# Queries projected turned in the first cross attention, its weight centring given to POOL as a chain of halvings, and idle products for TensorE

## The chip, the cores and the metric

The kernel runs on the 8 cores of one Trainium2 chip. Each core works on its own 8 of 64 batches and never speaks to another. The metric is the device time of the slowest core in microseconds (us).

The engines are named as in the profile: PE (TensorE, matrix products; PEld is its weight load), DVE (VectorE), ACT (ScalarE), POOL (GpSimd), and SP, whose queue issues all the DMA transfers. Each runs its own list of instructions in order, and waits for others on semaphores.

## The reference

A stack of six blocks, each added to x (64 batches x 32 tokens x 256), with a context of 64 x 257 x 256. The first block is the one that the change touches most:

```python
q = (layernorm(x) @ Wq + bq)      # 16 heads of 128
k = (ctx @ Wk + bk)               # 4 heads of 128, each shared by 4 query heads
v = (ctx @ Wv + bv)
q, k = rmsnorm(q, qn_w), rmsnorm(k, kn_w)          # over the 128 of a head
probs = softmax(q @ k.T / sqrt(128) + mask)        # 257 positions
x = x + (probs @ v) @ Wo
x = x + product_attention(layernorm(x))            # silu energies against 512 fixed keys, gated
x = x + experts(layernorm(x))                      # 8 routed (top 2) and 1 shared
x = x + cross_attention_of_layer_1(x, ctx)         # core attention in fp8 and cross attention, layer norms over heads
x = x + difference_attention(layernorm(x))
x = x + ffn(layernorm(x))
```

The layer norm over a head in layer 1 takes off a mean; the kernel takes it off the weights ahead of time: the 128 columns of each head in each row of `x1_wq` (256 x 2048) and `x1_wk` (256 x 1024) are centred, and the centred weights are stored in DRAM, from where layer 1 loads them. This is done once on each core.

## The kernel before

A core has 2 tiles (t, or i) of 128 tokens, each of 4 batches (b) of 32. The six blocks are stages: x0 (cross attention, tiles named `x_`), a0 (product attention, `a_`), e0 (experts, `e_`), c1 with x1 (`c_`, `x_`), a1 (difference attention, `a_`), f1 (`f_`). An `Era` clears its semaphores at its end, on POOL; e0 closes one, so that c1 begins after POOL's last instruction.

The order on each engine is written out by hand. In x0 the work goes in slots, one for each batch n = 0..7. In a slot PE projects the four keys (L526), DVE copies them out of PSUM with their bias (`copy_key`, L1080), ACT squares them (L820), PE adds the squares up (L534) and forms the scores of four units of 4 heads (L547). DVE scales a unit (L1099) and adds the mask and takes the minimum in one instruction (L1103), ACT takes the exponent (L834), DVE inverts the sum (L1109), ACT scales (L840), DVE transposes in blocks of 32 (`turn_probs`, L1121, and `turn_last`, L1128). The probabilities go through DRAM to come back turned (`x_probs_row`, `x_pT`; the 257th position as `x_last_row`, `x_last`), and two slots later PE weighs the context with them (L574), DVE copies that with the last position added (L1138), and PE projects the values (L582). SP issues a slot's stores and the loads in a fixed order, and after them one load of later weights.

Queries: PE projects a tile's 16 heads in four pieces of 128 x 512 (L509), DVE adds the bias, which PE had spread over the partitions (L483), ACT squares, DVE sums (L1067) and normalises (L1072), PE transposes 16 heads (L516), ACT copies (L811), POOL puts them in order by batch (L974).

Centring: a0 loads `x_staged_wq`, e0 `x_staged_wk`. DVE sums eight heads of 128 (L1534, `sum_piece`) and scales to a mean (L1536), POOL subtracts (L1541, `centre_piece`), SP stores. In a0 and e0 the weights of c1 are prepared too, on DVE (L1985 sum, L2004 upper, L2009 lower half of the split), POOL (L1992 centre) and ACT; in e0 at last POOL forms the lower halves of the output weights (L2033, `lower_out`), after ACT's upper ones (L2027, `upper_out`).

## Time and profile before

| what | value |
|---|---|
| median of 3 runs (lowest, highest) | 563.42 us (562.46, 580.3) |
| profiled execution | 563.03 us |
| its slowest core (2): span | 561.2 us |
| spans of cores 0 to 7 | 549.2, 557.9, 561.2, 555.1, 547.5, 555.2, 549.0, 556.3 us |
| median of die 0 and die 1 | 556.5 us at clock 0.924, 552.1 us at clock 0.930 |
| DMA | 66.02 MB, mean 118 GB/s |
| stages on core 2 | x0 to 174.2, a0 to 219.7, e0 to 253.0, c1 and x1 from 259.1 to 497, a1 to 531, f1 to the end |

The span runs from the first to the last instruction of core 2, and the profiled execution is 1.8 us longer than it. Clock is the mean of what was granted to TensorE, 1.0 being 2.4 GHz and 0.5 being 1.2 GHz. All numbers from the trace are of core 2.

### The profile page before, as it was taken

The numbers are of one execution on the slowest core, as the hardware profiler recorded it, in microseconds if no ns is written. First come the engines' busy times: TensorE is split into PE (matmuls) and PEld (weight loads), VectorE is DVE, ScalarE is ACT, GpSimd is POOL, SyncE is SP. The second block draws the span as 40 slices with busy tenths as digits, with TensorE's granted clock in tenths as the row PEclk, the third lists the DMA queues.
The fourth block names the chain that finished last, engine by engine and source line by source line (L and its number), as shares of the span: only waits on it lengthen the run. The fifth ranks groups of instructions, "written<-read, shape, count | busy, mean of one in ns | idle before, by whom it ended". The sixth has DMA issues, their size and how long they took to land. (4 is left out here: it accounts for less than half of the span.)

```text
span 561.2 us, 9235 instructions; the slowest of 8 cores (547.5 to 561.2 us)
## 1 busy us (share of the span) xinstructions
PE 452.6 (81%) x3192; PEld 316.1 (56%) x3192; DVE 349.8 (62%) x859; ACT 260.7 (46%) x713; POOL 101.2 (18%) x81
## 2 busy tenths in 40 slices
PE   5787978898677975992778679989999998974597
PEld 2444545665455743871557566557656775663375
DVE  1576666456343595794968957786776666448511
ACT  3655534334241772263855337653655445334230
POOL 0010010000000450376200306050100000669000
PEclk9999999999897897795989799999999999988589
DMA  6935776746803992822200253641277533000000
GB/s 151 294 96 113 152 175 165 180 85 151 185 0 131 299 314 59 279 76 77 75 1 2 85 164 109 164 138 46 98 220 203 151 113 130 1 1 4 1 0 20
DMA packets 50550, 66.02 MB, mean 118 GB/s; under 512 B 4748, under 2 KB 38212, under 8 KB 49224
## 3 DMA queue, kind: packets, MB, share of 16 engines
q1 hardware_dynamic: 50504, 65.43, 41.6%
q8 instruction: 26, 0.43, 0.3%
q14 instruction: 20, 0.16, 0.1%
HBM read 54.38 MB, written 11.04 MB: 117 GB/s over the span
## 5 line engine op out<-in xcount | busy, mean ns | idle before, releaser
L526 PE MATMUL x_Kb<-x_cT,x_wk 128*128 128x257 f32 x384 | 91.3, 387 | 15.0 <-DVE x_kT L1080 10.6
L526 PEld LDWEIGHTS x_Kb<-x_cT,x_wk 128*128 128x128 f32 x384 | 70.6, 189 | 37.9 <-issue 13.7
L574 PE MATMUL x_PC<-x_pT,x_cn 128*128 128x512 f32 x128 | 59.2, 606 | 2.9 <-DVE x_oT L1148 1.4
L834 ACT ACTIVATE x_pr<-x_pr,x_ntop 128x257 f32<-128x257 f32 x64 | 32.6, 510 | 49.6 <-DVE x_ntop L1103 32.3
L574 PEld LDWEIGHTS x_PC<-x_pT,x_cn 128*128 128x128 f32 x128 | 23.8, 192 | 30.7 <-issue 27.3
L1138 DVE SCALAR_TENSOR_TENSOR x_pcT<-x_last,x_cT,x_PC 128x512 f32<-128x512 f32 x32 | 23.7, 745 | 22.6 <-PE x_PC L574 18.5
L1080 DVE TENSOR_SCALAR x_kT<-x_Kb,x_vecs 128x257 f32<-128x257 f32 x64 | 30.4, 479 | 8.3 <-PE x_Kb L526 6.3
L820 ACT ACTIVATE x_sq<-x_Kb 128x257 f32<-128x257 f32 x64 | 24.4, 384 | 23.0 <-DVE x_kT L1080 22.1
L547 PE MATMUL x_Sb<-x_kT,x_qT 128*32 128x257 f32 (+1 forms) x512 | 34.8, 390 | 0.0
L840 ACT ACTIVATE x_pr<-x_pr,x_rps 128x257 f32<-128x257 f32 x64 | 29.5, 500 | 5.5 <-DVE x_rps L1109 5.0
L974 POOL COPY x_qT<-x_qTn 128x512 f32<-128x512 f32 x14 | 8.0, 613 | 127.2 <-DVE x_qT L1401 52.7
L1121 DVE STREAM_TRANSPOSE x_turned<-x_pr 128x256 f32<-128x256 f32 x56 | 21.4, 421 | 9.5 <-ACT x_pr L840 7.8
L1541 POOL TENSOR_TENSOR x_staged_wq<-x_staged_wq,x_staged_mean 128x1024 f32<-128x1024 f32 x4 | 7.6, 1897 | 108.1 <-DVE x_staged_mean L1536 107.9
L827 ACT ACTIVATE x_rs<-x_SSb,x_eps_h 128x257 f32<-128x257 f32 x24 | 11.4, 473 | 26.0 <-PE x_SSb L534 26.0
L547 PEld LDWEIGHTS x_Sb<-x_kT,x_qT 128*32 128x32 f32 x512 | 16.0, 111 | 12.7 <-issue 2.6
L582 PE MATMUL x_PC<-x_pcT,x_wv 128*128 128x128 f32 x128 | 18.1, 300 | 5.4 <-DVE x_pcT L1138 5.4
L582 PEld LDWEIGHTS x_PC<-x_pcT,x_wv 128*128 128x128 f32 x128 | 16.5, 209 | 9.6 <-DVE x_pcT L1138 7.1
L534 PE MATMUL x_SSb<-x_sq,x_ones 128*32 128x257 f32 x192 | 15.5, 393 | 7.5 <-ACT x_sq L820 6.6
L3321 POOL TENSOR_TENSOR f_wug<-f_raw 128x512 f32<-128x512 f32 x4 | 5.6, 1394 | 81.5 <-ACT f_raw L3315 81.5
L1091 DVE CUSTOM_DVE_ANT_0 x_pr<-x_Sb,x_rs 128x257 f32<-128x257 f32 x32 | 13.5, 422 | 9.5 <-ACT x_rs L829 8.7
L2106 POOL TENSOR_TENSOR x_wq_lower<-x_wk,x_wq_upper 128x512 fp32r<-128x512 f32 x8 | 10.2, 1302 | 45.7 <-ACT x_wk L2100 45.7
L1813 ACT ACTIVATE a_eT<-a_R 128x512 f32<-128x512 f32 x32 | 16.2, 630 | 3.1 <-PE a_R L1751 3.1
(355 smaller groups left out, 1018.7 us busy)
## 6 DMA issues: line engine op xcount, KB each, us to landing
x_probs_row<-x_turned SPq DMA_DIRECT2D x56, 128.0 KB, 2.5
x_pT<-x_probs_row SPq DMA_DIRECT2D x14, 512.0 KB, 4.0
x_cT<-in_ctxT SPq DMA_DIRECT2D x16, 257.0 KB, 7.4
x_cn<-in_ctx SPq DMA_DIRECT2D x16, 256.0 KB, 5.2
x_last<-x_last_row SPq DMA_DIRECT2D x14, 256.0 KB, 6.7
e_w<-in_e_w SPq DMA_DIRECT2D x3, 1152.0 KB, 18.3
c_staged_heads<-in_c_wqk SPq DMA_DIRECT2D x2, 1536.0 KB, 11.0
x_wq<-in_x_wq SPq DMA_DIRECT2D x4, 512.0 KB, 9.0
```

The lines of the kernel that those rows point to most:

```text
L526: m = pe.matmul(key_bank(t, j)[:, 0:SE], wk[:, c, g * HD:(g + 1) * HD], cT[:, b, c, :], start=c == 0, stop=c == HC - 1)
L534: m = pe.matmul(SSb[a * S:(a + 1) * S, 0:SE], ones[:], sq[:, (4 * y + a) % SQ, :], start=True, stop=True)
L547: m = pe.matmul(Sb[v % 2][a * S:(a + 1) * S, 0:KW], qT[:, b, J * g + j, :], kT[:, g, :], start=True, stop=True)
L574: m = pe.matmul(PC[h][:, :], cn[:, b % 2, c, h * P:(h + 1) * P], pT[:, c, :], start=c == 0, stop=c == KC - 1)
L582: m = pe.matmul(PC[0][:, g * P:(g + 1) * P], wv[:, c, g * HD:(g + 1) * HD], pcT[:, c, 0, g * P:(g + 1) * P], start=c == 0, stop=c == HC - 1)
L820: act.activation(sq[:, g % SQ, :], key_bank(t, j)[:, 0:SE] if L1 else kT[:, g, :], ACT.Square).then_inc(k_sq.sem, 1)
L834: act.activation(pr[:, v, :], pr[:, v, :], ACT.Exp, bias=ntop[:, u:u + 1], scale=1.0 if L1 else -1.0, accum_out=ps[:, u:u + 1]).then_inc(e ...
L840: act.activation(pr[:, v, :], pr[:, v, :], ACT.Copy, scale=rps[:, u:u + 1]).then_inc(pn_done.sem, 1)
L1080: dve.tensor_scalar(kT[:, g, 0:SE], key_bank(t, j)[:, 0:SE], by, None, op).then_inc(k_raw.sem, 1)
L1121: w = dve.transpose(turned[:, :, v * S:(v + 1) * S], pr[:, v, 0:LAST])
L1138: dve.scalar_tensor_tensor(pcT[:, h, b % NPC, :], last[:, b % NLAST, :], cT[:, b, h, LAST:SE], PC[h][:, :], ALU.mult, ALU.add).then_inc(pc ...
L1813: act.activation(eT[:, (EACH * k + r) % SLOTS, :], bank_of(("e", k, r))[:, :], ACT.Silu, scale=KSCALE).then_inc(act_freed, 1)
```

## The change

It has six parts.

1. x0's queries are projected turned: the weights are stationary and the tokens move, so that a head comes out as 128 features x 128 tokens (`project_queries_turned`, 8 matmuls for 4 heads). DVE adds the bias and writes them in order by batch. Nothing is transposed or copied again. The squares are summed by PE into one column per batch (`sum_query_squares`), and the factor is applied as the scalar of the scaling of the scores. The spreading of the bias is gone. The slots are written out anew for PE, ACT and DVE.
2. SP starts with the keys' weights and the first context, then the query weights; many small loads are one (`small`).
3. The centring of layer 1's weights is moved from a0 and e0 into x0, in three rounds through one buffer of 128 x 2048, all of it on POOL: seven halvings (`sum_half`) and a subtraction (`centre_half`) for each half round. SP loads 1 MB and stores 1 MB a round, behind the slot's other transfers.
4. Weights and context lie in DRAM by partition, so that a partition's part is one run of 2 to 16 KB in place of 1 to 2 KB pieces.
5. PE multiplies `ident` by itself where it would wait in a0 and a1 (`idle_products`, results not used).
6. In a0 and e0 the preparation of c1's weights comes earlier and, in part, on other engines.

The first matrix products of PE, before (L509 and L516 are the queries) and after:

```order
L494 MATMUL x_PC<-ident,x_xn 128x128 x2
L509 MATMUL x_PC<-x_wq,x_xnT 128x512 x4
L509 MATMUL x_Sb<-x_wq,x_xnT 128x512 x4
L526 MATMUL x_Kb<-x_cT,x_wk 128x257 x8
L516 MATMUL x_PC<-ident,x_qn 128x128 x8
L516 MATMUL x_Sb<-ident,x_qn 128x128 x8
L494 MATMUL x_PC<-ident,x_xn 128x128 x2
L534 MATMUL x_SSb<-x_sq,x_ones 32x257 x4
L547 MATMUL x_Sb<-x_kT,x_qT 32x257 x8
L509 MATMUL x_PC<-x_wq,x_xnT 128x512 x4
L547 MATMUL x_Sb<-x_kT,x_qT 32x257 x8
L526 MATMUL x_Kb<-x_cT,x_wk 128x257 x8
```

```order
L508 MATMUL x_PC<-ident,x_xn 128x128 x2
L553 MATMUL x_Kb<-x_cT,x_wk 128x257 x8
L524 MATMUL x_PC<-x_xnT,x_wq 128x128 x16
L537 MATMUL x_SSb<-x_ones,x_qsq 128x1 x4
L561 MATMUL x_SSb<-x_sq,x_ones 32x257 x4
L578 MATMUL x_Sb<-x_kT,x_qT 32x257 x4
L524 MATMUL x_PC<-x_xnT,x_wq 128x128 x8
L537 MATMUL x_SSb<-x_ones,x_qsq 128x1 x4
L578 MATMUL x_Sb<-x_kT,x_qT 32x257 x4
L524 MATMUL x_PC<-x_xnT,x_wq 128x128 x8
L537 MATMUL x_SSb<-x_ones,x_qsq 128x1 x4
L578 MATMUL x_Sb<-x_kT,x_qT 32x257 x4
```

The keys now come first, and the scores of the first unit stand after two of four query pieces; the other two, and a sum of squares each (L537), stand between the scores.

DVE from slot 0 into slot 1, before and after (`x_kT` the four key copies, `x_turned` and `x_last_rows` the turned probabilities on their way to DRAM):

```order
L1109 RECIPROCAL x_rps<-x_ps 128x1 x2
L1080 TENSOR_SCALAR x_kT<-x_Kb,x_bkv 128x257 x2
L1121 STREAM_TRANSPOSE x_turned<-x_pr 128x8x32 x2
L1128 STREAM_TRANSPOSE x_last_rows<-x_pr 128x128
L1080 TENSOR_SCALAR x_kT<-x_Kb,x_bkv 128x257 x2
L1067 TENSOR_REDUCE x_qss<-x_qsq 128x4 x2
L1072 TENSOR_TENSOR x_qn<-x_qn,x_qr 128x512 x2
L1099 SCALAR_TENSOR_TENSOR x_pr<-x_Sb,x_rs 128x257
L1103 ISA x_pr,x_ntop<-x_pr,x_mask 128x257
L1103 ISA x_ntop 128x1
L1099 SCALAR_TENSOR_TENSOR x_pr<-x_Sb,x_rs 128x257
```

```order
L1244 TENSOR_SCALAR x_kT<-x_Kb,x_small,x_qscale 128x257
L1275 RECIPROCAL x_rps<-x_ps 128x1
L1244 TENSOR_SCALAR x_kT<-x_Kb,x_small,x_qscale 128x257 x3
L1287 STREAM_TRANSPOSE x_turned<-x_pr 128x8x32 x2
L1294 STREAM_TRANSPOSE x_last_rows<-x_pr 128x128
L1265 SCALAR_TENSOR_TENSOR x_pr<-x_Sb,x_qr,x_rs 128x257
L1269 ISA x_pr,x_ntop<-x_pr,x_mask 128x257
L1269 ISA x_ntop 128x1
L1265 SCALAR_TENSOR_TENSOR x_pr<-x_Sb,x_qr,x_rs 128x257
L1269 ISA x_pr,x_ntop<-x_pr,x_mask 128x257
L1269 ISA x_ntop 128x1
```

The turned probabilities of the slot's second half have moved behind the fourth key copy, and the sums and products of the queries are gone.

DVE at the end of a0, before and after (L1985 and L2207 the sums of c1's weights, `a_og` the gated heads that the output projection waits for):

```order
L1985 TENSOR_REDUCE c_staged_means<-c_staged_heads 128x8
L1987 TENSOR_SCALAR c_staged_means<-c_staged_means 128x8
L1985 TENSOR_REDUCE c_staged_means<-c_staged_heads 128x8
L1987 TENSOR_SCALAR c_staged_means<-c_staged_means 128x8
L1846 SCALAR_TENSOR_TENSOR a_og<-a_O,a_gT 128x256
L2004 TENSOR_SCALAR c_wqk_upper<-c_staged_heads,c_row_scale 128x1024
L2009 SCALAR_TENSOR_TENSOR c_wqk_lower<-c_staged_heads,c_row_scale,c_wqk_upper 128x1024
L1846 SCALAR_TENSOR_TENSOR a_og<-a_O,a_gT 128x256
L2004 TENSOR_SCALAR c_wqk_upper<-c_staged_heads,c_row_scale 128x1024
```

```order
L2226 TENSOR_SCALAR c_wqk_upper<-c_staged_heads,c_row_scale 128x1024
L2231 SCALAR_TENSOR_TENSOR c_wqk_lower<-c_staged_heads,c_row_scale,c_wqk_upper 128x1024
L2226 TENSOR_SCALAR c_wqk_upper<-c_staged_heads,c_row_scale 128x1024
L2231 SCALAR_TENSOR_TENSOR c_wqk_lower<-c_staged_heads,c_row_scale,c_wqk_upper 128x1024
L2070 SCALAR_TENSOR_TENSOR a_og<-a_O,a_gT 128x256
L2207 TENSOR_REDUCE c_staged_means<-c_staged_heads 128x8
L2209 TENSOR_SCALAR c_staged_means<-c_staged_means 128x8
L2207 TENSOR_REDUCE c_staged_means<-c_staged_heads 128x8
L2209 TENSOR_SCALAR c_staged_means<-c_staged_means 128x8
L2070 SCALAR_TENSOR_TENSOR a_og<-a_O,a_gT 128x256
```

Two sums for c1's second set of heads, which e0 did before, now stand ahead of the last `a_og`; they wait for a load of 1.5 MB that is issued after the third row with `c_wqk_lower`.

The diff, cut to its core:

```diff
+def idle_products(pe, to, ident, count):
+    for _ in range(count):
+        pe.matmul(to, ident[:], ident[:], start=True, stop=True)
...
                 sp.dma_start(X[:, 0:1, :], x_rows[:, 0:1, :]).then_inc(loaded, 16)
                 sp.dma_start(ident[:], ident_src).then_inc(loaded, 16)
-                sp.dma_start(bq_rows[0:P:S, :], d["bq"]).then_inc(bias_in, 16)
+                sp.dma_start(small[:], d["small"]).then_inc(weights, 16)
+                sp.dma_start(wk[:], d["wk"].rearrange("p (c n) -> p c n", c=HC)).then_inc(key_weights, 16)
+                load_context(0, 0)
...
+                    if upcoming and i * BT + b in (1, 4, 7):
+                        upcoming.queries.store(sp, (i * BT + b) // 3)
+                    if upcoming and i * BT + b in (2, 5):
+                        upcoming.queries.load(sp, (i * BT + b + 1) // 3)
...
+            def project_queries_turned(t, v, to):
+                for a in range(4):
+                    for c in range(HC):
+                        m = pe.matmul(to[:, a * P:(a + 1) * P], wq[:, c, (4 * v + a) * HD:(4 * v + a + 1) * HD],
+                                      xnT[:, c, :], start=c == 0, stop=c == HC - 1)
+                m.then_inc(q_done.sem, 1)
+            def sum_query_squares(t, v):
+                pe.wait_ge(q_sq.sem, q_sq.now(t, v + 1))
+                if t == 0 and v:
+                    pe.wait_ge(q_log.sem, q_log.now(0, v))
+                elif t:
+                    pe.wait_ge(q_log.sem, q_log.now(0, 4))
+                    pe.wait_ge(k_log.sem, k_log.now(0, v + 1))
+                for b in range(BT):
+                    m = pe.matmul(SSQ[:, t, v, b:b + 1], qsq[:, v % 2, b, :], ones[:, 0:1],
+                                  start=True, stop=True)
+                m.then_inc(q_sum.sem, 1)
...
+            def first_slot():
+                pe.wait_ge(key_weights, 16)
+                for g in range(4):
+                    project_key(0, 0, g)
+                pe.wait_ge(xt_copied.sem, xt_copied.now(0, 1))
+                for v in range(2):
+                    pe.wait_ge(query_pieces[v], 16)
+                    project_queries_turned(0, v, PC[1 - v])
+                sum_query_squares(0, 0)
+                sum_squares(0, 0, 0)
+                scores(0, 0, 0)
+                for v in range(2, UNITS):
+                    pe.wait_ge(query_pieces[v], 16)
+                    pe.wait_ge(q_in.sem, q_in.now(0, v - 1))
+                    project_queries_turned(0, v, PC[1 - v % 2])
+                    sum_query_squares(0, v - 1)
+                    scores(0, 0, v - 1)
+                pe.wait_ge(q_in.sem, q_in.now(0, 3))
...
+            def batch_slot(n):
+                t, b = batch(n)
+                for g in range(4):
+                    project_key(t, b, g)
+                if n >= 2:
+                    weigh_context_free(n - 2)
+                if n <= BT:
+                    sum_query_squares(1, n - 1)
+                sum_squares(t, b, 0)
+                scores(t, b, 0)
+                scores(t, b, 1)
+                if n >= 2:
+                    if n == 2:
+                        pe.wait_ge(late_weights, 16)
+                    project_values(*batch(n - 2))
+                if n < BT:
+                    if n == 1:
+                        pe.wait_ge(q_in.sem, q_in.now(1, 1))
+                    project_queries_turned(1, n, PC[1])
+                if n == BT + 1:
+                    pe.wait_ge(out_weights, 16)
+                    project_out(0, range(NH))
+                scores(t, b, 2)
+                scores(t, b, 3)
...
+                if upcoming and cur:
+                    for r in ((0,), (1, 2))[i]:
+                        for z in range(2):
+                            upcoming.queries.sum_half(pool, r, z)
+                            upcoming.queries.centre_half(pool, r, z)
...
+            def copy_queries_turned(t, v, at):
+                dve.wait_ge(q_done.sem, q_done.now(t, v + 1))
+                src = at[:, :].rearrange("p (a b q) -> p b a q", a=4, b=BT)
+                bias = bq[:, 4 * v:4 * v + 4].unsqueeze(1).unsqueeze(3).to_broadcast([P, BT, 4, S])
+                dve.tensor_tensor(qT[:, t, :, 4 * v:4 * v + 4, :], src, bias, ALU.add).then_inc(q_in.sem, 1)
...
-                by, op = (vecs[:, 8:9], ALU.mult) if L1 else (bkv[:, 0, g:g + 1], ALU.add)
-                dve.tensor_scalar(kT[:, g, 0:SE], key_bank(t, j)[:, 0:SE], by, None, op).then_inc(k_raw.sem, 1)
+                src = key_bank(t, j)[:, 0:SE]
+                if L1:
+                    dve.tensor_scalar(kT[:, g, 0:SE], src, vecs[:, 8:9], None, ALU.mult).then_inc(k_raw.sem, 1)
+                else:
+                    dve.tensor_scalar(kT[:, g, 0:SE], src, bkv[:, 0, g:g + 1], qscale[:], ALU.add, ALU.mult
+                                      ).then_inc(k_raw.sem, 1)
...
-                    dve.scalar_tensor_tensor(pr[:, v, :], B[:, 0:SE], -1.0, rs[:, y, :], ALU.mult, ALU.mult
-                                             ).then_inc(s_read.sem, 1)
+                    dve.wait_ge(q_rs.sem, q_rs.now(t, v + 1))
+                    dve.scalar_tensor_tensor(pr[:, v, :], B[:, 0:SE], qr[:, t, v, b:b + 1], rs[:, y, :],
+                                             ALU.mult, ALU.mult).then_inc(s_read.sem, 1)
...
+            def batch_slot(n):
+                t, b = batch(n)
+                copy_key(t, b, 0)
+                invert_sum(*batch(n - 1), 3)
+                for g in range(1, 4):
+                    copy_key(t, b, g)
+                turn_probs(*batch(n - 1), 1)
+                turn_last(*batch(n - 1))
+                if n >= 2:
+                    for h in range(HC):
+                        copy_weighed(*batch(n - 2), h)
+                shift_scores(t, b, 0)
+                shift_scores(t, b, 1)
+                if n >= 2:
+                    copy_heads(*batch(n - 2))
+                invert_sum(t, b, 0)
+                if n < BT:
+                    copy_queries_turned(1, n, PC[1])
+                invert_sum(t, b, 1)
+                if n < LASTN:
+                    turn_probs(t, b, 0)
+                shift_scores(t, b, 2)
+                shift_scores(t, b, 3)
+                if n == BT + 1:
+                    add_output(0)
+                invert_sum(t, b, 2)
...
+    def sum_half(self, pool, r, z):
+        n, hs = 2 * r + z, slice(8 * z, 8 * z + 8)
+        pool.wait_ge(self.loaded, 16 * (r + 1))
+        x, w = self.raw[:, hs, :], HD // 2
+        while w:
+            to = self.sums[:, :, 0:w] if w > 1 else self.mean[:, hs].unsqueeze(2)
+            pool.tensor_tensor(to, x[:, :, 0:w], x[:, :, w:2 * w], ALU.add).then_inc(self.halved, 1)
+            self.halvings += 1
+            pool.wait_ge(self.halved, self.halvings)
+            x, w = self.sums[:], w // 2
+        pool.tensor_scalar(self.mean[:, hs], self.mean[:, hs], 1.0 / HD, None, ALU.mult).then_inc(self.summed, 2)
+    def centre_half(self, pool, r, z):
+        hs = slice(8 * z, 8 * z + 8)
+        pool.wait_ge(self.summed, 2 * (2 * r + z) + 2)
+        pool.tensor_tensor(self.raw[:, hs, :], self.raw[:, hs, :],
+                           self.mean[:, hs].unsqueeze(2).to_broadcast([P, 8, HD]), ALU.subtract
+                           ).then_inc(self.centred, 1)
...
+            core.load_heads(sp, 1)
...
                 core.centre_group(pool, 0, g)
+            for g in range(2):
+                core.centre_group(pool, 1, g)
...
             def prepare(k):
-                if k < 2:
-                    queries.sum_piece(dve, 2 * k)
-                    queries.sum_piece(dve, 2 * k + 1)
-                elif k == 2:
+                if k == 0:
                     core.vector_constants(dve)
-                    core.sum_group(dve, 0, 0)
-                elif k == 3:
-                    core.sum_group(dve, 0, 1)
-                    core.sum_group(dve, 0, 2)
-                elif 4 < k < 8:
-                    core.upper_group_vector(dve, 0, k - 5)
-                    core.lower_group(dve, 0, k - 5)
+                if k < 3:
+                    core.sum_group(dve, 0, k)
+                elif k < 6:
+                    core.upper_group_vector(dve, 0, k - 3)
+                    core.lower_group(dve, 0, k - 3)
+                elif k == 7:
+                    core.sum_group(dve, 1, 0)
+                    core.sum_group(dve, 1, 1)
...
         def _(pool):
-            for g in range(core.GROUPS):
-                core.centre_group(pool, 1, g)
-            for piece in (4, 5):
-                front.queries.centre_piece(pool, piece)
+            core.centre_group(pool, 1, 2)
             for j in range(2):
                 core.lower_out(pool, j)
...
-                    if e in (6, 7):
-                        core.upper_out(act, e - 6)
+                    if e < 2:
+                        core.upper_out(act, e)
+                    elif e < 5:
+                        core.upper_group(act, 1, e - 2)
...
             def weigh_values(t):
+                if t == 0:
+                    idle_products(pe, WB[:, 0:P], ident, 14)
...
+    by_partition = lambda w: w.reshape(-1, 128, w.shape[-1]).transpose(1, 0, 2).reshape(128, -1)
```

## Rows read from the trace of the kernel before

**Rows 1.** The page: busy time of each engine, and its share of the span.

```profile
PE 452.6 (81%) x3192; PEld 316.1 (56%) x3192; DVE 349.8 (62%) x859; ACT 260.7 (46%) x713; POOL 101.2 (18%) x81
```

**Rows 2.** Stretches: from:to, length, busy of PE, PEld, DVE, ACT, POOL; clock, DMA, GB/s.

```profile
0.00:41.20 41.20, 28.59 (x125) 14.77 (x125) 19.27 (x55) 21.92 (x74) 1.93 (x7) 1.00 0.67 180
...
89.60:137.70 48.10, 42.59 (x277) 28.06 (x279) 27.08 (x85) 19.60 (x54) 0.00 (x0) 1.00 0.63 145
...
174.20:219.70 45.50, 35.14 (x260) 23.48 (x260) 29.18 (x49) 25.18 (x44) 13.28 (x7) 0.81 0.69 229
```

**Rows 3.** Timeline of PE, start of the first stage: start, length, line, operation.

```profile
20.67 3.71 PE L526 MATMUL x_Kb<-x_cT,x_wk 128*128 128x257 f32 x16 [1.63 <-DMA x_cT<-in_ctxT]
...
27.07 0.66 PE L516 MATMUL x_Sb<-ident,x_qn 128*128 128x128 f32 x4 [0.34 <-DVE x_qn L1072]
...
30.38 3.70 PE L509 MATMUL x_PC<-x_wq,x_xnT 128*128 128x512 f32 x8
...
41.20 0.64 PE L534 MATMUL x_SSb<-x_sq,x_ones 128*32 128x257 f32 x8 [1.39 <-ACT x_sq L820]
```

**Rows 4.** Timeline of PE: the slot at 90 us, and the experts' narrow product.

```profile
91.03 2.05 PE L582 MATMUL x_PC<-x_pcT,x_wv 128*128 128x128 f32 x16
...
98.93 1.14 PE L526 MATMUL x_Kb<-x_cT,x_wk 128*128 128x257 f32 x4 [2.04 <-DVE x_kT L1080]
...
223.65 1.60 PE L2214 MATMUL e_T<-e_wr,e_xnT 128*128 128x8 f32 x8 [0.59 <-ACT e_xnT L1477]
```

**Rows 5.** Timeline of SP and DVE on x_last; the tile's time to landing.

```profile
92.62 0.47 SPq L420 DMA_DIRECT2D x_last<-x_last_row  x1
...
101.93 0.75 DVE L1138 SCALAR_TENSOR_TENSOR x_pcT<-x_last,x_cT,x_PC 128x512 f32<-128x512 f32 x1 [1.03 <-PE x_PC L574]
...
148.70 1.41 DVE L1138 SCALAR_TENSOR_TENSOR x_pcT<-x_last,x_cT,x_PC 128x512 f32<-128x512 f32 x2 [3.69 <-DMA x_last<-x_last_row]
...
DMA to landing us min/median/max: 5.0/9.4/10.1
```

**Rows 6.** Lines: count, min/median/max ns, first and last start; one POOL timeline row.

```profile
L1103 DVE CUSTOM_DVE_ANT_0 x_pr<-x_pr,x_mask x32: 426/428/654, 31.3 to 143.7; 128x257 f32<-128x257 f32 x32
...
L1966 DVE TENSOR_TENSOR c_lnw<-c_vecs,c_inv_in x3: 144/147/1533, 196.8 to 198.7; 128x2 f32<-128x2 f32 x3
...
80.28 2.28 POOL L974 COPY x_qT<-x_qTn 128x512 f32<-128x512 f32 x4 [49.28 <-ACT x_qTn L811]
...
L1541 POOL TENSOR_TENSOR x_staged_wq<-x_staged_wq,x_staged_mean x4: 1896/1897/1897, 190.1 to 196.4; 128x1024 f32<-128x1024 f32 x4
...
L2106 POOL TENSOR_TENSOR x_wq_lower<-x_wk,x_wq_upper x8: 1265/1272/1407, 264.9 to 315.5; 128x512 fp32r<-128x512 f32 x8
```

**Rows 7.** Product attention: timeline of PE; lines L1985, L2009; landing of c_staged_heads.

```profile
177.34 3.78 PE L1739 MATMUL a_R<-a_xnT,a_wq 128*128 128x256 f32 x8 [0.78 <-DVE a_xnT L1834]
...
189.47 1.99 PE L1739 MATMUL a_R<-a_xnT,a_wq 128*128 128x256 f32 x8
...
213.38 5.55 PE L1772 MATMUL a_R<-a_wo,a_og 128*128 128x256 f32 x16 [4.16 <-DVE a_og L1846]
...
L1985 DVE TENSOR_REDUCE c_staged_means<-c_staged_heads x6: 1205/1208/1221, 199.3 to 235.9; 128x8 f32<-128x1024 f32 x6
...
L2009 DVE SCALAR_TENSOR_TENSOR c_wqk_lower<-c_staged_heads,c_row_scale,c_wqk_upper x6: 1269/1284/1881, 207.3 to 249.4; 128x1024 fp32r<-128x1024 f32 x6
...
DMA to landing us min/median/max: 8.4/11.0/13.6
```

**Rows 8.** Timeline of POOL and DVE where the expert stage ends.

```profile
246.00 11.89 POOL L2033 TENSOR_TENSOR c_wo_part<-c_staged_out,c_wo_part 128x512 fp32r<-128x512 f32 x8 [1.53 <-ACT c_wo_part L2027]
...
259.15 0.06 DVE L2658 MEMSET c_eps<- 128x1 f32 x1 [6.18 <-PEq L45]
```

**Rows 9.** Timeline of PE in the difference attention.

```profile
508.13 1.03 PE L2957 MATMUL a_B<-a_wv,a_xnT 128*128 128x256 f32 x4
...
521.44 2.07 PE L2993 MATMUL a_B<-a_wo,a_aT 128*128 128x256 f32 x4 [0.47 <-ACT a_aT L3057]
```

522 lines of the change are left out of this document (294 added, 228 removed).

## The prediction

> **What bounds the kernel now.** I read the page first, then a table of stretches by stage, then PE's timeline inside the stages. PE is busy 81% of the span [rows 1], but with different limits: in the middle of x0 it is busy 42.6 of 48.1 us [rows 2], so a slot of 16 us is nearly PE's own work plus one wait. That wait is always the same: the fourth key's product waits 2.04 us for DVE's copy of an earlier key, because PE has two free key banks and DVE turns to the keys only after ACT's last exponents [rows 4]. At the start PE has nothing to do until 20.67, when the last of 3.1 MB of transfers lands [rows 3]. In a0 the clock is 0.81 and PE is busy 35 of 45.5 us [rows 2]: it starts at half clock, and at the end waits 4.16 us for the gated heads [rows 7]. Between e0 and c1 POOL works alone until 257.89 (246.00 + 11.89), and DVE begins c1 at 259.15 after 6.18 idle [rows 8]. In a1 the products after DVE's chains run at half clock [rows 9]. The span of 561.2 us and 1.8 around it make the profiled 563.0; the median of the three runs is 563.4. I sum against 563.0.
>
> **x0, the start.** Landing at 20.67 of 3.1 MB ordered ahead and including the first context, at 180 GB/s [rows 2], leaves 3.5 us of latency: 3.1 MB / 180 = 17.2, 20.7 - 17.2. Now 1.0 MB is ordered up to that context: 5.5 + 3.5 = 9.0 us, so the keys start 11.7 us earlier and end at 12.7. The query pieces (0.52 MB, 2.9 us each) land at 12, 15, 18 and 21. A piece costs 16 records of 128x128: 2.05 us [rows 4]. A sum of squares is 8 records, bounded above by the experts' 8 narrow records at half clock, 1.60 [rows 4], so 0.8 at full clock, and below by nearly 0. I take 0.8 since a weight load of 128 columns stands in each. First scores at about 19.8. From there to the second slot's sum of squares (row at 41.20, [rows 3]) PE must do two query pieces (4.1), the tokens' transposes (0.4), tile 1's first piece (2.05), four key products (4.0), three units of scores (1.6), and three sums (2.4): 14.6, and each piece hands a bank to DVE and ACT and back, 4 to 5 waits of about a microsecond. So 38.8 in place of 41.20: **-2.4** (ends -5 and 0).
>
> **x0, the slots with queries.** Before, tile 1 took four pieces of 512 (two of them are 3.70, so 7.4) and 16 transposes (four are 0.66, so 2.6) [rows 3]: 10.0. Now four pieces of 2.05 and four sums of 0.8 are 11.4: **+1.4**; that DVE loses its sums and products (L1067, L1072) buys nothing, since PE's wait in each slot ends on exponents and key copies, not on them. The reciprocal roots of tile 1's query sums, two short instructions, stand on ACT ahead of slot 4's exponents; no row has them in this shape, so I bound them by 0 and by 1 and take **+0.5**. With what the start gives this is -0.5.
>
> **x0, the turned probabilities.** They are now stored after the fourth key copy, 1.4 us later (two copies of 0.44 and the wait between). The transfers of `x_last` are issued later by as much. One issued at 92.62 takes 9.4 at the median and is used at 101.93, so nothing is left over; the last is waited for 3.69 us already [rows 5]. Each microsecond of lateness may cost one, or nothing where the larger descriptors shorten the 9.4. I take **+0.5** (ends 0 and 1.4 in each of six slots, 8).
>
> **x0, POOL's chain.** Six halves, each of a 128x512 sum (1.27), shorter ones (0.64, 0.33, 0.17 and three smaller, by the size), a scaling and a subtraction of 1.90 [rows 6]: 4.7 to 5 us a half, 30 us in three bursts, at about 37, 82 and 134 us. POOL is idle there, so its own time is free, unless it stops DVE. The trace shows that it can: the mask instruction L1103 (two tiles from SBUF) takes 0.428 and once 0.654; the 0.65 is the one that met a POOL copy at 80.28, and L1966, of 128x2, takes 0.147 and once 1.53 while POOL subtracts [rows 6]. So a DVE instruction with two SBUF operands waits for the end of POOL's instruction. Mean wait of one that meets a half: the squares of POOL's pieces, 1.27, 0.64, 0.33, 0.17, 1.90, summed (5.8) and divided by 2 x 5 us, 0.58. There are 4 such instructions in 16 us, so 7.5 in 30 us, and some more as the chain stretches; at 8 to 10, 5 us. They stand on the chain scores, exponents, key copy, fourth key that PE waits for; two thirds on the path, since the last burst falls where PE waits for `x_last` anyway: **+3.3** (ends 0 and 12, the second if every unit's L1103 in three slots waits out a 1.90).
> The Trainium skill, "GPSIMD Engine Reference", section "8. Key points", speaks against the move twice: GpSimd shares its SBUF interfaces with VectorE and contends with instructions of two SBUF inputs, and "for elementwise work, the DVE is structurally ~2× faster". The trace agrees with the first (0.654 for 0.428, 1.53 for 0.147); for the second, DVE's sum of a half is 1.21 [rows 7] where POOL's seven steps are 2.8. By the second rule alone x0 would gain if DVE kept the sums; by the rows DVE, on the way to each fourth key, would be held 6 x 1.4 = 8.3 for them, and by POOL's short pieces less than that.
>
> x0 together: -2.4 + 1.4 + 0.5 + 0.5 + 3.3 = **+3.3**.
>
> **a0.** POOL's subtractions and DVE's four sums of 1.21 [rows 7] leave. The product at 177.34 takes 3.78 at half clock where one at full clock takes 1.99 [rows 7], and the next is slow too: if eleven idle products bring the clock, -3.3, and -1.2 where PE waited for DVE. But the end of a0 is DVE's last `a_og`. Ahead of it now stand two sums for a load of 1.5 MB, issued after DVE's third lower split. The first of these splits was at 207.3 [rows 7]; they stand two groups of heads earlier now, so I put the third at 202. The load takes 8.4 to 13.6 [rows 7], with 4 MB of other loads in the longer; I take 6.9, since nothing else is on the queue, and two sums with their scalings are 2.8. `a_og` then comes at 211.7 in place of 212.3 or later (213.38 less the way to PE): **-0.6** (ends -3.5, the wait not binding, and +5.6, landing after 13.6).
>
> **e0 to c1.** POOL has three centrings fewer there (1.90 each), and its eight lower halves start after ACT's, at expert 0 rather than 6: about 230, so they end at 243 and POOL is no longer last. X is complete at 252.97 (259.15 - 6.18) [rows 8]; the clearing and starting that followed POOL, 259.15 - 257.89 = 1.3, now follow that: **-4.9**. I find no other wait for c1's weights.
>
> **a1.** Idle products hold the clock for the output product of tile 0, 2.07 to 1.03 [rows 9], and the transposes: **-1.4** (ends 0, and -3.5 if both tiles gain).
>
> **The layout.** Fewer, larger descriptors; outside the start no row has PE wait for weights: 0, with x0's end of 0 above.
>
> **Sum.** 3.3 - 0.6 - 4.9 - 1.4 = -3.6; 563.0 - 3.6 = 559.4, and **559.6** with the median 0.4 above the profiled run, half of it kept.
>
> **Rivals.**
> *Gains.* The landing of `x_last` shortens with the layout, the heads' load does not hold a0's end, and POOL meets few masks: x0 -2, a0 -3.5, e0 -4.9, a1 -3: 563.0 - 13.4, about **549.6**. For it speaks that none of the three waits is measured; against, the row with nothing left over.
> *POOL and late transfers, slower than before.* The place is the slots under POOL's bursts: every mask there waits, the turned probabilities are later still, the 1 MB loads and stores go ahead of the next slot's on SP's queue, and `x_last` is waited for. x0 +14 and the rest -5.5 gives **571.5**; it decides from where the path's waits in x0 pass 3.6 + 3.3 = 6.9 us. Against it speaks that POOL stood in DVE's way for one mask of 32 before, though it worked only 4 us.
> *The clock isn't held.* The idle products buy nothing in a0 and a1: without the 1.4 and the 0.6 the sum is 561.4, and up to **563** where the heads' load is late by as much.
> *The change isn't what it says.* If POOL were so late that SP's store of the centred weights blocked a slot's stores of probabilities, each would wait; the store of round 0 stands 9 us or more behind the end of POOL's burst, so I give it 1 in 50, in the slower case.
>
> **How the numbers follow.** The forecast's own case 0.47, gains 0.26, the clock not held 0.13, POOL and late transfers 0.14. The range must reach both 549 and 570: 548 to 570 leaves about 0.2 outside. A measurement of this kernel tells 2%, 11.3 us, from no change: below 552.1 or above 574.7. Of the gains' 0.26 nearly all lies below 552 or near, 0.22, and 0.04 from the forecast's tail; of the slower case half passes 574: 0.07. Faster 0.26, within 0.67, slower 0.07.
>
> **What would show it.** Keys start at 9.0 (not later than 11); the second slot's sum of squares at 38 to 39.5; the slots' 48 us become 49.5 to 51; DVE's mask instruction has a maximum near 2.3 us and a mean above 0.48; PE's first product in a0 at a clock above 0.9, and DVE idle before the sums at about 205 for the heads; the gap ahead of c1 at 1.3 us; the output product of a1's first tile at 1.03. I am wrong if c1 begins before 251 or after 262, or if x0 ends past 182.

## The result: slower by 3%, and x0 longer by more than the whole

| | before | after |
|---|---|---|
| median of 10 runs each, us | 568.98 (561.25 to 585.57) | 584.04 (575.36 to 622.12) |
| ratio after / before, 95% interval | | 1.0285 [1.0231, 1.0338] |
| profiled execution, us | 563.03 | 570.66 |
| span of its slowest core, us | 561.2 (core 2) | 568.9 (core 6) |
| all cores, mean end of the last write of `X` | 551.3 | 559.4 |

The time lies outside the range of the prediction, and on the slow side. In all ten of the executions after, and by their times in five of the ten before, the cores of a die or of a pair ran at a granted clock near 0.89 or lower and took some 15 us longer or more, so that the medians and their ratio hold more of that than of the change, why the changed kernel met it each time stays open, and the stages below are means over the cores that ran without it. The two profiled executions differ by 7.6 us, and their cores by 8.1.

The stages, read from the timelines of each core. A slot of x0 runs from PE's first sum of the keys' squares in it (L534, now L561) to the next one; the first column of x0 is the time at which that of the second slot begins, and x0 ends with the last write of `X` in it. All in us:

| kernel | to slot 2 | 3 slots | slot 4 | slots 5, 6 | rest | x0 | a0 | e0 | gap | c1, x1 | a1 | f1 | end |
|---|---|---|---|---|---|---|---|---|---|---|---|---|---|
| before | 39.5 | 48.8 | 13.8 | 34.3 | 33.1 | 169.4 | 44.3 | 33.9 | 6.2 | 236.2 | 33.7 | 27.7 | 551.3 |
| after | 41.8 | 51.8 | 18.1 | 35.3 | 34.9 | 182.0 | 45.0 | 33.1 | 1.2 | 236.8 | 33.2 | 28.1 | 559.4 |
| difference | +2.3 | +3.0 | +4.3 | +1.0 | +1.8 | +12.6 | +0.7 | -0.8 | -5.0 | +0.6 | -0.5 | +0.4 | +8.1 |

The busy line of the page and three stretches of the window table for core 6 (busy us and count of each engine, then PE's granted clock, DMA share, GB/s) answer to [rows 1, 2]:

```profile
PE 468.7 (82%) x3380; PEld 342.1 (60%) x3380; DVE 337.2 (59%) x832; ACT 253.0 (44%) x676; POOL 121.4 (21%) x122
```

```profile
20.00:42.00 22.00, 18.51 (x137) 15.64 (x130) 9.63 (x30) 11.15 (x32) 8.74 (x15) 0.84 0.48 166
42.00:76.00 34.00, 28.57 (x182) 19.11 (x182) 19.05 (x59) 14.67 (x39) 2.43 (x4) 0.85 0.60 154
93.00:112.00 19.00, 16.09 (x94) 9.81 (x92) 10.55 (x31) 6.95 (x20) 11.64 (x18) 0.91 0.53 159
```

PE is busier by 16 us. Some 8 of them are the 68 idle products of a0 and a1 (28 of these take 3.39 in a1); the rest is the lower clock, 0.84 to 0.91 in these stretches of x0, and more than the rest, since the queries' transposes are gone. DVE lost 12.6 us and ACT 7.7, which gained nothing.

**Slot 0.** PE's timeline of core 6 answers to [rows 3]:

```profile
9.23 6.30 PE L553 MATMUL x_Kb<-x_cT,x_wk 128*128 128x257 f32 x16 [2.12 <-DMA x_wk<-in_x_wk]
...
20.27 0.62 PE L578 MATMUL x_Sb<-x_kT,x_qT 128*32 128x257 f32 x8
...
24.16 2.05 PE L524 MATMUL x_PC<-x_xnT,x_wq 128*128 128x128 f32 x16
...
31.06 0.41 PE L508 MATMUL x_PC<-ident,x_xn 128*128 128x128 f32 x2 [3.49 <-DVE x_xn L1184]
31.31 1.48 PE L537 MATMUL x_SSb<-x_ones,x_qsq 128*128 128x1 f32 x8
32.72 1.08 PE L578 MATMUL x_Sb<-x_kT,x_qT 128*32 128x257 f32 x8
33.73 3.79 PE L524 MATMUL x_PC<-x_xnT,x_wq 128*128 128x128 f32 x16
37.31 4.17 PE L553 MATMUL x_Kb<-x_cT,x_wk 128*128 128x257 f32 x16
```

The keys start where they were forecast, at 9.2, but run at half clock: 16 products in 6.30, which at full clock are 3.7. The first scores stand at 20.3. Later PE waits 3.49 us for tile 1's normed tokens, and the products after that wait are doubled: a query piece 3.79 where the one at 24.16 took 2.05.

**The slots.** The same timeline in the third slot and in slot 4 answers to [rows 4]:

```profile
67.25 2.87 PE L553 MATMUL x_Kb<-x_cT,x_wk 128*128 128x257 f32 x12
72.37 1.98 PE L553 MATMUL x_Kb<-x_cT,x_wk 128*128 128x257 f32 x4 [2.24 <-ACT x_sq L936]
74.14 4.49 PE L605 MATMUL x_PC<-x_pT,x_cn 128*128 128x512 f32 x8
...
90.67 1.14 PE L553 MATMUL x_Kb<-x_cT,x_wk 128*128 128x257 f32 x4 [2.24 <-ACT x_sq L936]
...
106.24 1.72 PE L553 MATMUL x_Kb<-x_cT,x_wk 128*128 128x257 f32 x4 [2.91 <-ACT x_sq L936]
107.75 4.75 PE L605 MATMUL x_PC<-x_pT,x_cn 128*128 128x512 f32 x8
```

The fourth key's product now waits for ACT's square of a key, no longer for DVE's copy. On core 6 the waits of the first four slots are 2.77, 2.24, 2.24 and 2.91, on core 0 they are 2.77, 2.24, 2.25 and 4.16; before, the same four on core 2 were 2.56, 0.78, 1.93 and 2.04. After three of core 6's four waits the key's products and the eight of L605 run at or near half clock at first, 1.98 and 4.49 where 1.14 and 3.6 is full clock. On all eight cores the wait of slot 4 is 2.9 to 5.0, where it was 2.04 or 2.05, and in 20 to 112 us the granted clock is 0.89 to 0.93, where it was 0.94 to 1.00.

**POOL.** The line of the tile `x_mask` on core 6 and the timeline of one half of the chain on core 0 answer to [rows 6]:

```profile
L1269 DVE CUSTOM_DVE_ANT_0 x_pr<-x_pr,x_mask x32: 426/428/1761, 23.2 to 154.3; 128x257 f32<-128x257 f32 x32
```

```profile
94.28 1.27 POOL L1752 TENSOR_TENSOR x_staged_sums<-x_staged_weights 128x512 f32<-128x512 f32 x1 [49.31 <-DMA x_staged_weights<-in_x_wq]
95.62 2.65 POOL L1752 TENSOR_TENSOR x_staged_sums<-x_staged_sums 128x256 f32<-128x256 f32 x5
98.35 0.20 POOL L1752 TENSOR_TENSOR x_staged_mean<-x_staged_sums 128x8 f32<-128x8 f32 x1
98.71 0.23 POOL L1756 TENSOR_SCALAR x_staged_mean<-x_staged_mean 128x8 f32<-128x8 f32 x1 [0.16 <-POOL x_staged_mean L1752]
99.03 1.90 POOL L1761 TENSOR_TENSOR x_staged_weights<-x_staged_weights,x_staged_mean 128x1024 f32<-128x1024 f32 x1
```

A half takes 6.3 to 6.6 us with its gaps, not 5. The mask instruction has a maximum of 1.76 us; on core 6 the 32 of them take 15.8 us in all, 2.1 more than 32 x 0.428.

**a0.** DVE's and PE's timelines of core 0 answer to [rows 7], where the times are from before's core 2:

```profile
209.49 0.42 DVE L2070 SCALAR_TENSOR_TENSOR a_og<-a_O,a_gT 128x256 f32<-128x256 f32 x1
215.92 1.22 DVE L2207 TENSOR_REDUCE c_staged_means<-c_staged_heads 128x8 f32<-128x1024 f32 x1 [6.02 <-DMA c_staged_heads<-in_c_wqk]
217.18 0.17 DVE L2209 TENSOR_SCALAR c_staged_means<-c_staged_means 128x8 f32<-128x8 f32 x1
217.26 1.21 DVE L2207 TENSOR_REDUCE c_staged_means<-c_staged_heads 128x8 f32<-128x1024 f32 x1
218.50 0.85 DVE L2209 TENSOR_SCALAR c_staged_means<-c_staged_means 128x8 f32<-128x8 f32 x1
219.26 0.41 DVE L2070 SCALAR_TENSOR_TENSOR a_og<-a_O,a_gT 128x256 f32<-128x256 f32 x1
```

```profile
184.53 1.99 PE L1961 MATMUL a_R<-a_xnT,a_wq 128*128 128x256 f32 x8 [0.34 <-DVE a_xnT L2058]
...
211.59 1.07 PE L1986 MATMUL a_O<-a_eT,a_vw 128*32 128x256 f32 x16 [0.89 <-ACT a_eT L2037]
219.82 5.15 PE L1994 MATMUL a_R<-a_wo,a_og 128*128 128x256 f32 x16 [7.16 <-DVE a_og L2070]
```

a0's first product runs at full clock, 1.99 where it was 3.78. But DVE stands 6.02 us before the two sums, waiting for their load, and PE waits 7.16 for the last `a_og`, more than the 4.16 of before.

**The gap and a1.** DVE's first instruction of c1, and PE's output products of the two tiles of a1 (core 6), answer to [rows 8, 9]:

```profile
263.96 0.06 DVE L2870 MEMSET c_eps<- 128x1 f32 x1 [1.21 <-PEq L45]
```

```profile
527.70 1.13 PE L3209 MATMUL a_B<-a_wo,a_aT 128*128 128x256 f32 x4 [0.47 <-ACT a_aT L3273]
...
534.95 2.07 PE L3209 MATMUL a_B<-a_wo,a_aT 128*128 128x256 f32 x4 [0.47 <-ACT a_aT L3273]
```

**The turned probabilities at the end of x0** answer to [rows 5]. SP and PE of core 6 after, with the window row of the 5 us in which the stores go out, and then of core 2 before:

```profile
137.21 0.43 SPq L1738 DMA_DIRECT2D x_staged_weights<-in_x_wq  x1
145.06 1.89 SPq L403 DMA_DIRECT2D x_probs_row<-x_turned  x4
150.88 0.38 SPq L413 DMA_DIRECT2D x_pT<-x_probs_row  x1
155.65 6.45 PE L605 MATMUL x_PC<-x_pT,x_cn 128*128 128x512 f32 x8 [3.76 <-issue]
143.00:148.00 5.00, 5.00 (x28) 2.40 (x30) 2.91 (x6) 1.34 (x4) 0.00 (x0) 1.00 0.98 305
```

```profile
134.20 1.85 SPq L393 DMA_DIRECT2D x_probs_row<-x_turned  x4
138.33 0.37 SPq L403 DMA_DIRECT2D x_pT<-x_probs_row  x1
142.81 3.67 PE L574 MATMUL x_PC<-x_pT,x_cn 128*128 128x512 f32 x8 [0.66 <-issue]
```

DVE waits less for `x_last`: on six cores 1.4 to 3.7 us before, on two cores 1.62 and 1.13 after. But PE now waits for `x_pT`. Before, 4.0 to 4.2 us lay between SP's first store of the last turned probabilities and the load of `x_pT`, which is issued when the stores have landed; after, 5.1 to 6.8. The 1 MB load of the centring, issued at 137.21, is still on its way on every core (11.9 us on core 6, to 149.1), and the DMA share is 0.98. PE's wait in that place is 0.2 to 1.5 us before (mean 0.7) and 0.5 to 4.8 after (mean 3.0), and the eight products behind it take 5.3 to 6.5 on five cores in place of 3.67. No run leaves that load out, so its part is read from the trace and not shown by an experiment.

### The profile page after: what moved, and what is told of

The parts are those of the page before. It is cut to its first block and busy times, and to the rows that moved or that the text cites. A ratio compares the mean times of both kernels' runs of the same rounds, so it can differ in the third digit from the quotient of the medians.

```text
span 568.9 us, 9598 instructions; the slowest of 8 cores (556.7 to 568.9 us)
## 1 busy us (share of the span) xinstructions
PE 468.7 (82%) x3380; PEld 342.1 (60%) x3380; DVE 337.2 (59%) x832; ACT 253.0 (44%) x676; POOL 121.4 (21%) x122
## 5 line engine op out<-in xcount | busy, mean ns | idle before, releaser
L553 PE MATMUL x_Kb<-x_cT,x_wk 128*128 128x257 f32 x384 | 96.4, 403 | 17.2 <-ACT x_sq L936 13.0
L553 PEld LDWEIGHTS x_Kb<-x_cT,x_wk 128*128 128x128 f32 x384 | 74.2, 199 | 40.1 <-ACT x_sq L936 15.4
L605 PE MATMUL x_PC<-x_pT,x_cn 128*128 128x512 f32 x128 | 66.4, 667 | 7.1 <-issue 3.8
L950 ACT ACTIVATE x_pr<-x_pr,x_ntop 128x257 f32<-128x257 f32 x64 | 32.6, 510 | 57.3 <-DVE x_ntop L1269 38.9
L605 PEld LDWEIGHTS x_PC<-x_pT,x_cn 128*128 128x128 f32 x128 | 26.9, 217 | 39.9 <-issue 36.0
L1752 POOL TENSOR_TENSOR x_staged_sums<-x_staged_weights 128x512 f32<-128x512 f32 x6 | 7.8, 1303 | 123.0 <-DMA x_staged_weights<-in_x_wq 91.3
L1265 DVE SCALAR_TENSOR_TENSOR x_pr<-x_Sb,x_qr,x_rs 128x257 f32<-128x257 f32 x32 | 15.2, 476 | 22.7 <-PE x_Sb L578 9.0
L943 ACT ACTIVATE x_rs<-x_SSb,x_eps_h 128x257 f32<-128x257 f32 x24 | 11.4, 474 | 38.8 <-PE x_SSb L561 38.8
L1244 DVE TENSOR_SCALAR x_kT<-x_Kb,x_small,x_qscale 128x257 f32<-128x257 f32 x32 | 16.8, 539 | 16.8 <-PE x_Kb L553 16.8
L2214 POOL TENSOR_TENSOR c_staged_heads<-c_staged_heads,c_staged_means 128x1024 f32<-128x1024 f32 x6 | 11.4, 1897 | 70.9 <-DVE c_staged_means L2209 70.7
L578 PEld LDWEIGHTS x_Sb<-x_kT,x_qT 128*32 128x32 f32 x512 | 15.6, 111 | 11.2 <-issue 1.4
L936 ACT ACTIVATE x_sq<-x_Kb,x_small 128x257 f32<-128x257 f32 x32 | 14.4, 468 | 15.5 <-DVE x_kT L1244 15.5
L561 PE MATMUL x_SSb<-x_sq,x_ones 128*32 128x257 f32 x192 | 15.4, 392 | 6.5 <-ACT x_sq L934 5.2
L1269 DVE CUSTOM_DVE_ANT_0 x_pr<-x_pr,x_mask 128x257 f32<-128x257 f32 x32 | 15.8, 495 | 5.9 <-DVE x_pr L1265 5.9
## 6 DMA issues: line engine op xcount, KB each, us to landing
e_w<-in_e_w SPq DMA_DIRECT2D x3, 1152.0 KB, 14.8
```

Of the source, the lines that this page charges most:

```text
L553: m = pe.matmul(key_bank(t, j)[:, 0:SE], wk[:, c, g * HD:(g + 1) * HD], cT[:, b, c, :], start=c == 0, stop=c == HC - 1)
L578: m = pe.matmul(Sb[v % 2][a * S:(a + 1) * S, 0:KW], q, kT[:, g, :], start=True, stop=True)
L605: m = pe.matmul(PC[h][:, :], cn[:, b % 2, c, h * P:(h + 1) * P], pT[:, c, :], start=c == 0, stop=c == KC - 1)
L950: act.activation(pr[:, v, :], pr[:, v, :], ACT.Exp, bias=ntop[:, u:u + 1], scale=1.0 if L1 else -1.0, accum_out=ps[:, u:u + 1]).then_inc(e ...
L1244: dve.tensor_scalar(kT[:, g, 0:SE], src, bkv[:, 0, g:g + 1], qscale[:], ALU.add, ALU.mult).then_inc(k_raw.sem, 1)
L1269: dve.tensor_tensor_reduce(pr[:, v, :], pr[:, v, :], mask[:], 1.0, 3.0e38, ALU.add, ALU.min, ntop[:, u:u + 1]).then_inc(top_done.sem, 1)
```

## The experiments

Each of e1 to e7 and e9 is the changed kernel with one edit. Results are the stages as above; the medians of two to eight runs stand beside them and tell little, since they hold what was said of the clock.

How far one program differs from itself can be read from e2 and e9, which leave x0 as it is: x0 ends at 179.4 in e2 and at 176.3 in e9 (two cores), where the changed kernel has 182.0. So a difference of 5 us in x0 as a whole proves little. The parts tell more. In these three executions the cores lie between 40.7 and 42.7 to the second slot, 49.1 and 53.4 in three slots, 16.5 and 19.6 in slot 4, 34.7 and 36.4 in slots 5 and 6, and 31 and 38 in the rest. An edit is seen where its cores leave these ranges.

**e1, idle products in x0's waits.**

```diff
+                pe.wait_ge(s_read.sem, s_read.now(0, 2))
+                idle_products(pe, Sb[1][:, 0:P], ident, 8)
                 transpose_tokens(1)
...
+                    if g == 3:
...
+                        idle_products(pe, Sb[0][:, 0:P], ident, 7)
                     project_key(t, b, g)
...
+                idle_products(pe, Sb[0][:, 0:P], ident, 4)
                 transpose_tokens(0)
+                idle_products(pe, Sb[0][:, 0:P], ident, 4)
```

> The changed kernel, with idle products for PE (results not used) in x0 alone: 4 before and 4 after the first tokens' transposes, 8 ahead of the second tile's transposes in slot 0, and 7 ahead of each slot's fourth key, where PE waits. Nothing of the work is changed. Theory 1 (the lost time of x0 is mostly PE at half clock after waits): the doubled products vanish, the keys' first 16 records take 3.7 instead of 6.3, the slots at 18.3 fall to 16.6, x0 ends at about 175 in the mean of the cores instead of 182.0. Theory 2 (it is waits and added work, the clock a by-product): x0 ends at 181 to 183. Theory 3 (POOL's chain in DVE's way): no change either.

Measured: 40.4 to the second slot (after 41.8), three slots 49.0 (51.8), slot 4 17.8 (18.1), x0 177.0 (182.0). Median 578.41, the kernel before 574.84 beside it. On core 0 the first keys take 4.54 (6.30), and in slot 1 the fourth key and the products behind it run at full clock on all eight cores. Three slots are 48.6 to 50.1 on all of them. So up to the end of these slots some 4 us are the clock; x0 as a whole gives 5.0, but the rest of it can't be told apart. Slot 4 keeps its length.

**e2, the second heads' sums and centrings in e0.**

```diff
-                elif k == 7:
-                    core.sum_group(dve, 1, 0)
-                    core.sum_group(dve, 1, 1)
...
+            for g in range(core.GROUPS):
+                core.centre_group(pool, 1, g)
...
+                        if e < 3:
+                            core.sum_group(dve, 1, e)
+                        elif 4 <= e < 7:
+                            core.lower_group(dve, 1, e - 4)
```

> The changed kernel, with the two sums of c1's second set of heads, which stand on DVE ahead of the last gated heads of a0, moved back into e0 with their centring, one for each of experts 0 to 2. Theory (the sums wait for a load issued at 209, and PE for the gated heads behind them): DVE's wait of 6.0 for the load and PE's of 7.2 go, a0 takes 38 instead of 44.9 in the mean, the start of c1 stays 1.2 behind e0's end; the whole 5 to 7 us less. Rival (the wait only moves to e0, whose DVE has no room): a0 38, e0 38 instead of 33.0, the whole within 1 us.

Measured: a0 36.3 (after 45.0), e0 32.8, gap 1.2; median 571.13. On core 1 the last product now reads

```profile
206.61 1.07 PE L1984 MATMUL a_O<-a_eT,a_vw 128*32 128x256 f32 x16 [0.89 <-ACT a_eT L2035]
208.40 3.69 PE L1992 MATMUL a_R<-a_wo,a_og 128*128 128x256 f32 x16 [0.72 <-DVE a_og L2068]
```

The wait falls from 7.16 (core 0) to 0.72 and the product runs at full clock: 6.4 + 1.5 of the 8.7. a0 is 36.3 on all six cores that are read. e0 and the gap take the moved work for nothing.

**e3, no chain on POOL in x0** (leaves out the centring of layer 1's query and key weights).

```diff
-                            upcoming.queries.sum_half(pool, r, z)
-                            upcoming.queries.centre_half(pool, r, z)
+                            pool.wait_ge(upcoming.queries.loaded, 16 * (r + 1))
+                            pool.sem_inc(upcoming.queries.centred, 1)
```

> The changed kernel without POOL's 54 instructions of the centring in x0: the weights are loaded and stored as they come, not centred. Theory 3 (POOL holds up DVE's mask instruction on the path): the mask's excess of 2 to 5 us a core goes and x0 ends about 5 us earlier, 177. Theory 1 (the clock): x0 ends 0.5 to 2 us earlier, since the masks held up are few and the last of them lie where PE waits for transfers.

Measured: three slots 49.6, slot 4 16.4, x0 177.3; median 565.64. Slot 4 is 16.4 on all eight cores and its wait 2.90 or 2.91 (2.91 to 4.98 with the chain), and the mask takes 0.43 each time. So the chain costs 3.9 in the slots 1 to 4, and 4.7 of x0 as a whole, where 3.3 was forecast for it. The clock from 42 to 76 us is 1.00 on seven cores of eight here; on core 1 it is 0.85, without any POOL work.

**e4, one sum of query squares for four** (leaves out the sums of the other three batches).

```diff
-                for b in range(BT):
-                    m = pe.matmul(SSQ[:, t, v, b:b + 1], qsq[:, v % 2, b, :], ones[:, 0:1],
-                                  start=True, stop=True)
+                m = pe.matmul(SSQ[:, t, v, :], qsq[:, v % 2, 0, :], ones[:, 0:BT], start=True, stop=True)
```

> The changed kernel with one product of 128 rows and 4 columns in place of the four of one column in each of the 8 sums of query squares (the factors of three batches of four are wrong). PE's 0.95 becomes about 0.25, 0.7 less in each of eight places. Theory 1 with these light products as a cause of the half clock: x0 ends 7 us or more earlier. Theory of work alone: 8 x 0.7 = 5.6 less, where PE is the bound, so 3 to 5.6.

Measured: 39.3 to the second slot, three slots 51.1, x0 177.5; median 567.91. The sums take 0.95 each in the trace; most of what they cost is in slot 0, where the cores are at 38.0 to 40.9. The means of the slots stay in the unedited range.

**e5, the bank free at DVE's copy**, ACT squaring the copied key, as before the change.

```diff
-                pe.wait_ge(k_sq.sem, k_sq.after(t, key_held(j) + 1))
+                bank_read = k_sq if L1 else k_raw
+                pe.wait_ge(bank_read.sem, bank_read.after(t, key_held(j) + 1))
...
-                    act.activation(sq[:, g % SQ, :], key_bank(t, j)[:, 0:SE], ACT.Square, bias=bkv[:, 0, g:g + 1]
+                    act.activation(sq[:, g % SQ, :], kT[:, g, 0:SE], ACT.Square, scale=inv_qscale[:]
```

> The changed kernel with ACT squaring the keys out of SBUF again (scaled back by the reciprocal of the factor), so that a bank of keys is free for PE at DVE's copy, as before the change, and not at ACT's square. Theory (part of each slot's longer wait is this hand-over, 0.5 each): PE's wait ahead of the fourth key falls from 2.2 to 1.7, x0 ends 3 to 4 us earlier, more where the clock then holds. Rival (the wait ends on the exponents in any case): 0 to 1 us.

Measured: three slots 47.0 (after 51.8), slot 6 13.4 (14.8), slot 4 17.9 (18.1), x0 177.1; median 572.81. On core 1:

```profile
67.66 1.14 PE L555 MATMUL x_Kb<-x_cT,x_wk 128*128 128x257 f32 x4 [1.37 <-DVE x_kT L1248]
68.63 3.59 PE L607 MATMUL x_PC<-x_pT,x_cn 128*128 128x512 f32 x8
```

The wait is 0.87 shorter, 1.37 for 2.24 in the slots 2 and 3 of all eight cores, and the clock holds there. Three slots are 46.0 to 47.8 on all of them, below every unedited core, and 1.8 shorter in the mean than before the change, with the sums and the chain in them. The rival, 0 to 1 us, is out: up to the sum of the last slot x0 is 6.2 shorter.

**e6, tile 1's tokens normed earlier in slot 0, and the probabilities turned two key copies earlier.**

```diff
+                dve.wait_ge(begin[3], 16)
+                token_stats(1)
                 shift_scores(0, 0, 0)
...
+                norm_tokens(1)
                 invert_sum(0, 0, 0)
...
+                copy_key(t, b, 1)
                 turn_probs(*batch(n - 1), 1)
                 turn_last(*batch(n - 1))
+                for g in range(2, 4):
+                    copy_key(t, b, g)
```

> The changed kernel with two orders put right on DVE and ACT: tile 1's token statistics and norm come two units of scores earlier in slot 0, and the turned probabilities of a slot's second half go out after the second key copy, as before the change. Theory: PE's wait of 3.5 us in slot 0 falls under 1 and the half clock behind it goes, the second slot's sum of squares comes at 38.5 instead of 41.8; the tail from the last slot's sum of squares to x0's end is 1.5 to 3 us shorter than 34.9. Rival (ACT's later work ends the first slot in any case): the second slot's sum at 41, the tail as it was.

Measured: 36.2 to the second slot (after 41.8), but three slots 53.5 (51.8), rest 32.6 (34.9), x0 176.2; median 575.51. On core 5:

```profile
27.51 0.41 PE L508 MATMUL x_PC<-ident,x_xn 128*128 128x128 f32 x2
28.01 1.02 PE L537 MATMUL x_SSb<-x_ones,x_qsq 128*128 128x1 f32 x8
28.96 0.64 PE L578 MATMUL x_Sb<-x_kT,x_qT 128*32 128x257 f32 x8
29.53 2.05 PE L524 MATMUL x_PC<-x_xnT,x_wq 128*128 128x128 f32 x16
31.42 3.72 PE L553 MATMUL x_Kb<-x_cT,x_wk 128*128 128x257 f32 x16
```

PE's wait of 3.49 is gone and all that followed it runs at full clock: 1.0 for 1.5, 2.05 for 3.79, 3.72 for 4.17. The 5.6 us are that wait and the slower products behind it; all eight cores are at 35.6 to 36.9. What the turns do is not told: 1.7 more in the slots is at the edge of what one program differs by, and 2.3 less in the rest is within it.

**e7, the sums of x0's chain on DVE** (one reduction of 1.2 us for a half).

```diff
-                            upcoming.queries.sum_half(pool, r, z)
                             upcoming.queries.centre_half(pool, r, z)
...
+                if n in (1, 4, 7):
+                    upcoming.queries.sum_half(dve, n // 3, 0)
                 shift_scores(t, b, 0)
...
+                if n in (1, 4, 7):
+                    upcoming.queries.sum_half(dve, n // 3, 1)
```

> The changed kernel with the sums of the centring made by DVE, one reduction of 128x1024 and a scaling for each half, in slots 1, 4 and 7 (one half ahead of the first scores, one at the slot's end); POOL only subtracts. It tells what the chain of halvings itself is worth. Theory 3 (the chain holds up the masks): half of the 4.7 that leaving out all of POOL's work gave comes back, but DVE's 8.3 of sums stand on the path to scores and keys, so x0 ends within 2 us of the changed kernel, 181 to 184. Rival (DVE has room): x0 ends at 178.

Measured: three slots 52.7, slot 4 19.0, x0 182.9 (after 182.0); median 582.98. The means of the slots lie in the unedited range, so this run shows only that sums on DVE, where they take a third of POOL's time, are no gain to be seen; e15 tells more.

**e8, four edits together**: those of e1, e2, e5 and e6.

> The changed kernel with four mends at once: the second heads' sums in e0 (e2), the idle products in x0 (e1), the bank free at the copy (e5), the two orders (e6); POOL's chain stays. Theory (the parts add up where they are at different places): a0 at 36.5, x0 ends at about 171, the slowest core 12 to 17 us below the changed kernel, 2 to 7 us below the kernel before. Rival (the idle products fill what the other two free, and stand in PE's way): x0 at 176, about equal to the kernel before.

Measured: 37.5 to the second slot, three slots 47.2, slot 4 15.5, x0 170.4, a0 36.3, end 540.0; median 565.52, the kernel before 573.66. The lowest run is 548.89, before's 564.41.

**e9, the changed kernel without its idle products** in a0 and a1.

```diff
-    for _ in range(count):
-        pe.matmul(to, ident[:], ident[:], start=True, stop=True)
+    return
```

> The changed kernel without its idle products in a0 and a1. It tells what they are worth. My terms: in a0 3.3 + 1.2 of gain hidden behind the wait for the second heads, so a0 is as long or up to 1 us longer (45 to 46); in a1 0.5 us longer, 33.7 instead of 33.2. Rival (they cost later what they give: f1 began at half clock in the changed kernel): a1 33.7, f1 27.7 instead of 28.1, the sum unchanged.

Measured, on cores 5 and 6 alone: a0 48.6 and 46.5, where the changed kernel has 44.5 and 46.4 on the same cores and 45.0 over all; a1 33.1 and 33.8, f1 28.1 and 27.3; median 588.49. The first products of a0 run at half clock again (3.28 for eight). With two cores the gain of a0 is only bounded, 0 to 4 us; none shows in a1 and f1 together.

**e10**, e8 without the chain (its centring left out, as in e3):

> The kernel of e8 without POOL's centring in x0 (weights stored uncentred). Theory (the chain's price is masks on the path and does not depend on the mends): x0 ends 4 to 5 us before the 170.4 of e8, at 166. Rival (most of the 4.7 was half clock behind the longer waits, which e8 no longer has): x0 ends 1 to 2.5 us earlier, 168 to 169.

**e11**, e8 with the probabilities turned late, as in the changed kernel:

> The kernel of e8 with the turned probabilities of a slot's second half behind the fourth key copy again, as in the changed kernel. In e6 the slots 1 to 3 took 53.5 instead of 51.8 and the tail 32.6 instead of 34.9. Theory (early turns shorten the tail by 2 and cost nothing in the slots): x0 ends 2 us later, 172.5. Rival (they hold up the third and fourth key copies as much as they shorten the tail): x0 at 170.4 again.

**e12**, e8 without the idle products of e1, so e2, e5 and e6 alone:

> The kernel of e8 without the idle products in x0 (those of a0 and a1 stay). Theory 1 (the clock falls where PE waits, and idle products hold it): the first keys at half clock and some slots again with products at half clock, x0 ends 3 to 4 us later than 170.4. Rival (with shorter waits the clock holds by itself, and the idle products stood in the way of the fourth key): x0 ends at 170 or before.

| kernel | to slot 2 | 3 slots | slot 4 | rest | x0 | a0 | end | median, us |
|---|---|---|---|---|---|---|---|---|
| e8 | 37.5 | 47.2 | 15.5 | 35.1 | 170.4 | 36.3 | 540.0 | 565.52 |
| e10 | 38.0 | 45.9 | 14.9 | 35.2 | 169.5 | 36.3 | 539.5 | 563.18 |
| e11 | 37.8 | 46.8 | 15.5 | 35.6 | 170.7 | 36.3 | 540.4 | 569.76 |
| e12 | 37.1 | 47.7 | 16.6 | 33.0 | 167.7 | 36.3 | 535.9 | 563.45 |

The time at which the probabilities are turned is worth 0.4, not told from nothing, once the bank is free at the copy. With the idle products in x0 the chain costs 0.9 of x0 and 1.9 in the slots 1 to 4. Without the idle products e12 ends 4 us earlier, but e13 below is the same program and ends at 540.9, after e8's 540.0. Up to the sum of the last slot the three are at 135.3 (e8), 134.7 (e12) and 135.9 (e13): the slots 5 and 6 are 1.8 shorter without idle products, and slot 4 is 1.1 and 2.4 longer. So with the other edits in place the idle products, which gave 4 us alone, give nothing.

**e13, e14, e15: the kernel of e12 again**, as it is, without the chain (left out as in e3), and with the chain's sums on DVE as in e7.

> The kernel of e12 again (the changed kernel, with the second split's sums in e0, the bank free at DVE's copy, tile 1's tokens normed first in slot 0, the turned probabilities stored two copies earlier), for its ratio against the kernel before. The stages of e12 say that it ends 15 us earlier than the kernel before on undisturbed cores (535.9 against 551.3): 548 against 563, a ratio of 0.973. If the gain were an accident of one profiled execution, the ratio would stand at 0.99 to 1.00.

> The kernel of e13 without the sums and centrings of POOL's chain in x0 (leaves them out, the query weights there are not centred). In the changed kernel the chain cost 4.7 us of x0, in the mended kernel with idle products 0.9. Theory that the chain costs only where the fourth key's wait ends on DVE or ACT by a hair: x0 ends 0.5 to 1.5 earlier than in e13. Rival, that the idle products hid the rest: 3 to 5 earlier.

> The kernel of e13 with the sums of the weight rows in x0 as one DVE instruction for a half (1.21 us) in place of POOL's halvings; POOL scales and subtracts as before. By the price of the chain in e14's theory DVE's sums cost x0 0 to 2 us more than POOL's chain; by the skill's rule that POOL is the slower place for elementwise work, x0 would end 1 or more earlier.

| kernel | to slot 2 | 3 slots | slot 4 | rest | x0 | a0 | end | time, us |
|---|---|---|---|---|---|---|---|---|
| e13 | 37.2 | 47.6 | 17.9 | 35.1 | 171.0 | 36.3 | 540.9 | median 560.6 |
| e14 | 37.0 | 47.0 | 13.9 | 36.3 | 167.6 | 36.3 | 536.5 | one run, 546.25 |
| e15 | 37.0 | 49.1 | 18.7 | 35.8 | 173.8 | 36.3 | 543.9 | one run, 554.85 |

e13 is faster than the kernel before: median 560.6 for 571.7, ratio 0.982 [0.9755, 0.9886]; that it is faster by 2% is not shown, and the ratio of 0.973 that was expected lies below the interval. Its x0 is 3.3 later than e12's, the same program on another chip, and 2.1 of that is the rest behind the slots, so one execution tells x0 to some 3 us. What the chain does is seen inside slot 4, PE on core 0 of e13 and on core 7 of e14:

```profile
95.71 1.14 PE L555 MATMUL x_Kb<-x_cT,x_wk 128*128 128x257 f32 x4 [3.28 <-DVE x_kT L1248]
96.69 5.29 PE L607 MATMUL x_PC<-x_pT,x_cn 128*128 128x512 f32 x8
```

```profile
91.81 1.14 PE L555 MATMUL x_Kb<-x_cT,x_wk 128*128 128x257 f32 x4 [2.03 <-DVE x_kT L1248]
92.78 3.60 PE L607 MATMUL x_PC<-x_pT,x_cn 128*128 128x512 f32 x8
```

With the chain the wait is 1.25 longer and the eight products behind it take 1.69 more at a lower clock. Without it slot 4's wait is 2.03 or 2.04 and slot 4 13.9 to 14.1 on all eight cores; with it, on the six cores of e13 that are read, they are 2.10 to 4.99 and 15.8 to 19.8. The cause of the longer wait stands in DVE's lines by form for 20 to 170 us, e13's core 0 and e14's:

```profile
L1273 DVE CUSTOM_DVE_ANT_0 x_pr<-x_pr,x_mask 128x257 f32<-128x257 f32 x32 | 19.1, 598 | 5.9 <-DVE x_pr L1269 5.9
```

```profile
L1273 DVE CUSTOM_DVE_ANT_0 x_pr<-x_pr,x_mask 128x257 f32<-128x257 f32 x32 | 13.7, 427 | 5.9 <-DVE x_pr L1269 5.9
```

5.4 us of masks on that core are waiting behind POOL. The chain's price is 4.6 us up to the end of slot 4 (3 slots and slot 4 are 65.5 in e13, 60.9 in e14); the rest of x0 is 1.2 longer without it. On DVE the sums make the same stretch 67.8, 2.3 more than on POOL in e13 and 3.5 more than in e12, from one run. In e15 DVE makes the scaling too, other than its expectation says.
The Trainium skill, "GPSIMD Engine Reference", section "8. Key points", says "For elementwise work, the DVE is structurally ~2× faster." The trace agrees that DVE is the faster place, though by three times here, 1.2 us for the reduction of a half against 3.8 for seven halvings. But DVE is what PE waits for, and in e15 x0 came out longer.

**What the parts add up to.** x0 up to the sum of its last slot, that is x0 less the rest:

| kernel | up to the last slot's sum | less than after |
|---|---|---|
| before | 136.3 | 10.8 |
| after | 147.1 | |
| e5, bank | 140.9 | 6.2 |
| e6, orders | 143.6 | 3.5 |
| e3, no chain | 143.0 | 4.1 |
| e12 and e13, bank and orders | 134.7 and 135.9 | 12.4 and 11.2 |
| e14, bank, orders and no chain | 131.3 | 15.8 |

(e12 to e14 hold e2's edit too, which is not in x0.) The three causes give 13.8 one by one and 15.8 together, so they add, within what executions differ by. With all three gone x0 is 5.0 shorter than before up to there: that much the rest of the change brings in x0, and it was hidden.

## Why the prediction was wrong

**x0, the start: sign wrong.** The keys at 9.0 and the first scores at 19.8 came as worked out (8.9 and 20.3), the second slot at 38.8 did not (41.8). The step that failed is "4 to 5 waits of about a microsecond": one of them, for tile 1's tokens, is 3.49, since DVE norms them only behind the scaling of the third unit's scores, and what follows it runs at half clock. The keys' half clock, 6.30 for 3.7, was in no term either. (That PE had nothing to do until 20.67 before the change was a misreading: it projected queries from 8.45 to 19.04. The sum doesn't rest on it.) e6 takes the wait out and comes to 36.2 to 37, below the forecast.

**x0, the slots: the largest miss, and its step was not there.** The diff lets PE write a key bank only after ACT's square where it was DVE's copy. I costed the copies, the sums and the turns and gave this edit nothing. e5 undoes it alone: three slots 47.0 for 51.8, and 6.2 up to the last slot's sum. The wait that [rows 4] show at 2.04 was the place to ask who frees the bank now. Worse, the sum took every wait as time once: a wait of 2.24 in place of 1.93 costs 0.3 by itself, but behind the waits of 2.24 the clock falls on four cores in slot 2 and on two in slot 3, where the products of L605 take 4.3 to 4.5 for 3.6, and behind the longer waits of slot 4 it falls on all eight (4.5 to 5.7). e1, which fills the waits and shortens no work, gives back some 4 us of this.

**Query pieces and their sums: sizes right.** A piece takes 1.95 to 2.05, a sum 0.95 where 0.8 was put.

**Turned probabilities: small, as put, but the wait is another one.** Against PE's last sum the last stores go out 1.4 later on four cores of eight, as worked out, and `x_last`, on which the term was put, is waited for less than before. What is late is `x_pT`, by 2.3 us in the mean, and the trace puts at least part of that on the 1 MB load ahead of the stores. e11 gives the place of the turns 0.4, and in e14, which turns early, PE's wait for `x_pT` is still 1.3 to 5.7. So the term had the size of the turns about right, and the load's share stood at nothing; the rest of x0 is 1.8 longer.

**POOL's chain: the mechanism right, the size short.** A mask waits for POOL's instruction, up to 1.76 (2.3 was forecast), and the waiting sums to 1.9 to 5.5 us on a core, where 5 was put and two thirds of it taken. It still cost 3.9 (e3) and 4.6 (e13 against e14) up to the end of slot 4 for the 3.3 forecast; the products at a lower clock behind the longer wait are part of that.

**a0: -0.6 forecast, +0.7 measured.** The gain at the start was smaller than the 4.5 taken: PE is done with all but the last product 31.4 us after a0's start, where it took 33.4 to 35.3 before (33.9 in the mean, 35.3 on core 2). The order of the load and the sums was right, and so was that they set the end. The sizes were a little off: on core 0 the load was issued 28.4 us after a0's start where the forecast had 27.8 (202 less 174.2), it landed in 6.3 where it had 6.9, and the sums with their scalings took 3.4 where it had 2.8. The last `a_og` so began 38.2 after a0's start in the mean, where 37.5 was forecast. And core 2, the reference, was itself late before, at 38.9, where the mean was 37.5; against the mean nothing was left to gain. e2 moves the sums behind a0: 36.3. The rival of gains had -3.5 for this case; it was -8, of which some 2.5 are the start, 3.4 the wait of 4.16 that falls to 0.72, and 2 the last product at full clock.

**e0 to c1: right**, -5.0 for -4.9 with the gap at 1.2; and e2 shows room for two sums and three centrings more.

**a1: -0.5 for -1.4.** The first tile's output product went to 1.13, the second's stayed at 2.07, and f1 gave 0.4 back. e9 shows no gain of the idle products here beyond its own spread.

**The rivals.** The slower one, 571.5, is nearest to the profiled 570.66, but mostly by luck. It had POOL and late transfers: POOL's chain gives some 4 us, and of the transfers only `x_pT` at the end of x0 was late, by 2.3. The larger part is the bank and the order of the tokens, which no case held. Its place, the fourth key's wait, was right.

**The whole.** The profiled execution is 11.1 above the 559.6 of the forecast, and x0, with +12.6 for +3.3, is 9.3 of that. The further 13.4 up to the median of 584.04 belong to no stage and to no term.

What stays open: why some cores fall to half clock behind the same waits of 2.24 and 2.77 at which others hold it, how much of the late `x_pT` is the 1 MB load, and what else of x0's last 32 to 36 us differs between executions of one program.

## What to carry to other kernels

Where PE waits in every round for a buffer, read in the diff who gives that buffer back, before and after, and cost that line first, however small the edit looks. A wait on PE is paid twice when the clock falls behind it. Idle products bring back only the second payment, and nothing once the waits themselves are short. Take the causes out one by one and together, and learn first how far an unedited stage differs between executions. Work moved onto an idle engine, or a sum put ahead of the last output of a stage, is free only if nothing it shares (a port, a load in flight) stands before that stage's end.

## What the runs showed of the hardware

- The waits of the fourth key at 2.03 to 2.05 us (before, e14) and at 1.37 in the slots 2 and 3 (e5) left the clock at full on every core. At 2.24 the same products ran sometimes at full clock (1.14) and sometimes not (1.98). At 2.77 they held it on seven cores of e3 and fell on one (2.08), and before the change 2.56 left them at 1.14 on the cores 0, 2, 4 and 6, but in e13 the products behind a wait of 2.10 took 5.37 for 3.60. So the wait alone does not tell.
- POOL's short dependent steps cost more than their sizes: five halvings from 128x256 down take 2.3 us, an addition of 128x8 0.20, and 0.16 to 0.18 lies between the last of them.
- A custom DVE instruction with two SBUF tiles takes 0.43 us in all 32 places without POOL's chain (e3, e14), and up to 1.76 beside it, where POOL's instructions are up to 1.90 long.
- With a 1 MB load on its way the DMA share was 0.98, and on the eight cores 5.1 to 6.8 us lay between the first store of the probabilities and the load that waits for the stores, in place of 4.0 to 4.2.
- Idle products gave x0 some 4 us where the fourth key's waits were 2.2 us and more (e1), and nothing where most were 1.4 (e8 ends at 540.0, the same kernel without them at 535.9 and 540.9).
